# Twelve 256 KB loads of the opening issued as three loads of 1 MB

**Trace summary.** The page is one execution under the profiler, slowest core; times in us unless marked ns, Lnnn a source line. Parts: engine busy times, 40 slices in busy tenths (PEclk is TensorE's granted clock), DMA queues, the critical chain, the costliest instruction groups (busy, mean ns, idle before and its releaser), DMA issues.

```text
span 729.2 us, 11463 instructions
## 1 busy us (share of the span) xinstructions
PE 719.8 (99%) x3624; PEld 609.4 (84%) x3624; DVE 471.2 (65%) x839; ACT 485.3 (67%) x1330; POOL 384.4 (53%) x331
## 2 busy tenths in 40 slices
PE   8999999999999999999999999999999999999998
PEld 7887788888888888888888888888878888888876
DVE  5877766655565665556566555556787976768731
ACT  6889887667677775767787576767868644443231
POOL 3756565445465562546565354434688645444343
PEclk9999999999999999999999999999999999999999
DMA  8504342232343322333332333122554123222231
GB/s 315 165 15 145 117 142 90 87 102 88 102 131 112 106 72 87 116 89 122 119 104 90 111 92 108 53 73 80 172 173 127 37 94 102 73 87 61 70 131 58
DMA packets 70428, 76.86 MB, mean 105 GB/s; under 512 B 7904, under 2 KB 42080, under 8 KB 70368
## 3 DMA queue, kind: packets, MB, share of 16 engines
q1 hardware_dynamic: 70080, 75.86, 32.9%
q10 hardware_dynamic: 288, 0.26, 0.1%
HBM read 57.21 MB, written 18.87 MB: 104 GB/s over the span
## 4 chain that ended last, share of the span: by engine, by line
PE 88%; ACT 5%; POOL 2%; DVE 2%; DMA 1%; issue 1%; SPq 0%; ACTq 0%; DVEq 0%; POOLq 0%
PE bank L506 27%; PE bank L507 27%; PE bank L508 27%; PE bank L588 6%; ACT prob L919 1%; ACT prob L927 1%; DMA q_rot<-in_ctx_t 1%; ACT swap L906 1%; PE bank L525 1%; ACT swap L905 1%; POOL wo_lo L1468 1%; DMA pt_raw<-p_scratch 0%; ACT prob L854 0%; DVE acc L1425 0%; POOL pt_lo L1468 0%
## 5 line engine op out<-in xcount | busy, mean ns | idle before, releaser
L1504 POOL TENSOR_TENSOR q_rot<-rope_c,rope_s 128x512 f32<-128x512 f32 x64 | 82.8, 1293 | 169.2 <-DVE rope_s L1216 169.2
L1211 DVE TENSOR_TENSOR rope_c<-bank,tables 128x512 f32<-128x512 f32 x80 | 55.4, 692 | 148.2 <-ACT swap L906 148.2
L905 ACT ACTIVATE swap<-bank 64x512 f32<-64x512 f32 x80 | 47.7, 596 | 110.8 <-PE bank L508 110.5
L506 PE MATMUL bank<-xn_hi,wq_hi 128*128 128x512 f32 x256 | 102.4, 400 | 0.5 <-DVE xn_lo L1121 0.3
L507 PE MATMUL bank<-xn_lo,wq_hi 128*128 128x512 f32 x256 | 100.0, 391 | 0.0
L506 PE MATMUL bank<-wo_hi,ot_hi 128*128 128x512 f32 x256 | 99.9, 390 | 0.0
L508 PE MATMUL bank<-xn_hi,wq_lo 128*128 128x512 f32 x256 | 99.7, 390 | 0.0
L508 PE MATMUL bank<-wo_hi,ot_lo 128*128 128x512 f32 x256 | 99.7, 389 | 0.0
L507 PE MATMUL bank<-wo_lo,ot_hi 128*128 128x512 f32 x256 | 99.6, 389 | 0.0
L919 ACT ACTIVATE prob<-bank,nmax 128x128 f32<-128x128 f32 x256 | 89.9, 368 | 1.4 <-DVE nmax L1235 1.3
L927 ACT ACTIVATE prob<-prob,rinv 128x128 f32<-128x128 f32 x240 | 77.0, 394 | 12.6 <-DVE rinv L1239 12.5
(11 more groups left out here) (202 smaller groups left out, 1798.8 us busy)
## 6 DMA issues: line engine op xcount, KB each, us to landing
p_scratch<-turned SPq DMA_DIRECT2D x64, 256.0 KB, 2.0
pt_raw<-p_scratch SPq DMA_DIRECT2D x256, 64.0 KB, 2.0
raw<-in_w_ffn SPq DMA_DIRECT2D x55, 256.0 KB, 2.8
raw<-in_wq SPq DMA_DIRECT2D x32, 256.0 KB, 2.8
raw<-in_wo SPq DMA_DIRECT2D x32, 256.0 KB, 2.9
raw<-in_wk SPq DMA_DIRECT2D x8, 256.0 KB, 2.7
acc<-in_x SPq DMA_DIRECT2D x8, 256.0 KB, 6.6
out<-acc SPq DMA_DIRECT2D x8, 256.0 KB, 2.1
```

Of the source, the lines that this page charges most:

```text
L506: pe.matmul(out_ps, lh, rh, start=first, stop=False)
L905: act.activation(swap[0:P // 2, n % 2, :], ps[P // 2:P, :], ACT.Copy)
L1211: dve.tensor_tensor(heads(rope_c[:, n % 2, :]), heads(ps_rope[n % 2][:, :]), over_heads(cos_k if unit[2] == 0 else cos_q), ALU.mult).then_ ...
L1504: pool.tensor_tensor(rotated(unit), rope_c[:, n % 2, :], rope_s[:, n % 2, :], ALU.add).then_inc(rot_ok, 1)
```

**Timings so far.**

| what | before |
|---|---|
| median of 3 runs | 731.52 us |
| the profiled execution's own time | 730.97 us |
| its span | 729.2 us |
| TensorE matmul busy | 719.8 us (99%) |
| TensorE weight load busy | 609.4 us (84%) |
| ScalarE / VectorE / GpSimd busy | 485.3 / 471.2 / 384.4 us |
| DMA moved, mean | 76.86 MB, 105 GB/s |
| granted TensorE clock | 1.0 |

**Reference program.**

```python
q = rope(layernorm(x) @ wq)        # 32 heads of 128
k = rope(ctx @ wk); v = ctx @ wv   # 8 key/value heads of 128
w = softmax(where(mask, q k^T / sqrt(128), -1e9))
x = x + tanh(g_xattn) * ((w v) @ wo)
h = silu(layernorm(x) @ W_gate.T) * (layernorm(x) @ W_up.T)
x = x + tanh(g_ffn) * (h @ W_down.T)
```

**Patch.** Rows 0 to 3 of x, contexts 4 to 7, and rows 4 to 7 of x are each loaded by one DMA with one semaphore, in the places of the list where four DMAs stood. Contexts 1 to 3 stay single. ScalarE's splits of contexts 4 to 7 and VectorE's statistics wait on the semaphore of the whole group.

```diff
-            x_in = [sem(f"x_in{b}") for b in range(B)]
-            c_in = [sem(f"c_in{b}") for b in range(B)]
+            x_in = [sem(f"x_in{half}") for half in range(2)]
+            c_in = [sem(f"c_in{b}") for b in range(HALF + 1)]
...
-            def load_x(b):
-                sp.dma_start(acc[:, b, :], x[b]).then_inc(x_in[b], 16)
+            def load_x(half):
+                rows = slice(half * HALF, (half + 1) * HALF)
+                sp.dma_start(acc[:, rows, :], x[rows].rearrange("b s d -> s b d")).then_inc(x_in[half], 16)
...
-            for b in range(HALF):
-                load_x(b)
-            for b in range(HALF, B):
-                load_c(b)
+            load_x(0)
+            sp.dma_start(q_rot[:, 1, :, :], ctx_t[HALF:].rearrange("b p k r -> p b (k r)")).then_inc(c_in[HALF], 16)
             sp.dma_start(tables[:, :, :], rope.rearrange("n p r -> p n r")).then_inc(tables_in, 16)
             for h in range(HPG):
                 load_w(("q", 0, h))
-            for b in range(HALF, B):
-                load_x(b)
+            load_x(1)
...
             def split_c(b):
-                act.wait_ge(c_in[b], 16)
+                act.wait_ge(c_in[min(b, HALF)], 16)
...
                 if total < B:
-                    dve.wait_ge(x_in[b], 16)
+                    dve.wait_ge(x_in[b // HALF], 16)
```

**After the run.** Change in run time: +0.29%.

The kernel after takes 733.70 us (median of 7 runs, 733.09 to 734.51) against 731.08 us before (7 runs, 730.29 to 732.52). The ratio is 1.0029, with a 95% interval of 1.0016 to 1.0042: slower by about 2.1 us by the ratio, 2.6 us by the medians. The profiled execution took 733.54 us, its span (first to last instruction) is 731.0 us, 1.8 us longer than before.

The account below looks back on a forecast made before the run. The prediction took the kernel to be bound by the loads where the change acts, DMA engines 9 tenths busy. Losses of 0.4, 0.2 and 0.3 us summed to 0.9 us slower; it predicted 732.3 us, range 730.9 to 734.0.

Parts of the forecast that it names:

- the first: GpSimd's rest of context 4, for which TensorE waits, ready at about 16.2 us instead of 15.82: 0.4 us lost.
- the second: VectorE's rest of context 5 comes behind the late v results of row 2: perhaps 0.2 us more.
- the third: ScalarE, up to 2 us late, gives rows 2 and 3 of x just after their transposes' time, 22.71 us: 0.3 us more.
- The term that was mis-sized: Contexts' group load: lands at about 14.3 us, 0.4 us gain allowed for, so ScalarE resumes 1.6 us later.
- The gain: DMA queue: filling the 321 and 333 GB/s slices up to 380 brings later loads forward by perhaps 0.4 us.
- The step that was wrong: Statistics of x, on VectorE: claimed to have room in both halves, with no loss counted for them.
- The rival: TensorE, in the experiments: its lower granted clock, not the waits for whole groups, costs the time; no chance given.

**Why the direction was right and the size was not.**

**Main cause.** Joining four loads makes their first user wait for the fourth, and here three engines that go through their lists in order stand ahead of TensorE's v products of contexts 4 and 5. The product of context 4 started 1.59 us late (17.41 us against 15.82), because the low part of context 4, the rest that GpSimd makes of it, came late; a second wait of 0.54 us, at 30.75 us, brought TensorE to 2.06 us, and nothing was added after it. Joining rows 0 to 3 of x alone cost 0.20% (interval 0.09 to 0.32), joining contexts 4 to 7 alone 0.17% (0.05 to 0.28), all three groups 0.29% (0.16 to 0.42). The intervals are too wide to tell 0.29 from the sum of the two, but the traces show why the two need not add up: both delays end at the same instruction, GpSimd's low part of context 4. Single 256 KB loads with the same waits cost 0.17% (0.07 to 0.27), so more than half of the loss, by the middle values, needs no 1 MB transfer.

**What held.** The forecast was 0.8 us slower, with a 0.9 us sum; about 2.1 us were measured by the ratio. The time is within the stated range, but of the three outcomes that had chances it is the one given 0.30 (slower by over 0.2%), not the one given 0.62 (within 0.2%). The mechanism of the forecast was that ScalarE splits context 4 late, that GpSimd's low part and then TensorE follow, and that fewer issues save nothing. All of that is in the trace: DMA engines 9 tenths busy as before, ScalarE standing 3.45 us for the group, TensorE late at context 4. Of its three terms the first, 0.4 us at context 4, was 1.59; the second, 0.2 us for the low part of context 5, did not come (TensorE's product of it is 1.59 us late too, with no wait of its own); the third, 0.3 us for ScalarE's lateness at the transposes of rows 2 and 3 of x, did not show there (they came 1.59 us late, no more than context 4's product), but further on, as the wait at 30.75 us that made TensorE 0.47 us later.

**The term that was mis-sized.** The group of contexts was taken to land at 14.3 us, with 0.4 us gained by a fuller queue (12.73 us and 2.1 us less 0.4 give 14.4). ScalarE took it up at 15.35 us, 2.6 us late instead of 1.6, and TensorE's product of context 4 was 1.59 us late instead of 0.4. The gain did not come: the DMA rate between 5 and 10 us, in slices of 1.25 us, was 280 to 342 GB/s, against 321 to 368 before. Why the group landed later still is open. With contexts 4 to 7 alone joined ScalarE took them up at 14.46 us, near the forecast; with single loads and the same waits at 15.68 us, and there the rate was 258 to 357 GB/s, so a low rate and a late landing do not need 1 MB transfers.

**The step that was wrong.** The prediction said that the statistics of x have room in both halves. For rows 0 to 3 they have none. Before, VectorE took row 0's statistics at 11.37 us without a wait; after, it waited 1.24 us, until 12.58, for all four rows. GpSimd's layernorm scale of rows 0 and 1 waits for these statistics and stands ahead of context 4's low part in GpSimd's list. That was so before the change too: ScalarE had split context 4 by 13.36 us, and GpSimd began the low part at 14.47 us, behind the scale. With x alone joined TensorE stood 2.09 us there although every context came singly. With GpSimd's two operations exchanged in that kernel this wait vanished and the span fell from 730.7 to 729.8 us (729.2 before), the median span of all runs from 1.75 to 0.7 us above before; the time itself (0.15%, interval 0.06 to 0.24) does not show the difference clear of noise. The 0.6 us left stand with a wait for context 5, whose low part VectorE makes behind the same statistics. With the exchange made in the kernel with all three groups nothing came back (0.32%, interval 0.20 to 0.45), since the contexts hold the same instruction until nearly the same time. So it is luck that the step left out cost little on top: its wait ended within 0.3 us of the one that was foreseen (15.74 and 15.98 us).

**The rival.** After the change TensorE's granted clock was 0.50 (1.2 GHz) from 8.7 to 12.1 us, behind two waits of 0.72 and 0.57 us, and the products before context 4 took 1.5 us longer. No run shows that this cost time here. With x alone joined, and with contexts alone joined, the loss came at a clock of 1.00. With zero products put into the two waits the clock stayed at 1.00 there and TensorE stood 2.17 us for context 4, but the clock fell behind that wait instead, and the kernel took 0.48% more than before (0.33 to 0.63). In the kernel after, the slow stretch lay ahead of a wait that was there anyway: an estimate from these 1.5 us is that at full clock TensorE would have come to context 4 by so much earlier and waited for the same low part.

**On pages.** The Trainium skill, "DMA: Bandwidth & Descriptors", Rules for kernel authors, asks for at least 1 MiB per DMA for maximum bandwidth. The traces here show no gain by that rule: from 15 to 20 us the rate was 389 GB/s before and 384 after. The same page of the Trainium skill says, under Anatomy of one DMA and of GpSimd's own path, that the semaphore can't fire until the last byte has landed. These loads are issued by SyncE, and the trace agrees in that no row of x was taken up before 12.58 us.

**Open.** Whether the 1 MB transfers add to the waits: 0.29% against 0.17% for single loads with the same waits, in overlapping intervals; the median spans, 2.8 against 1.7 us above before, hint at some 1 us. Rows 4 to 7 of x joined alone were not tried; VectorE shows no wait for them (24.06 us). Why the kernel with zero products is slower still is not known either, beyond the 1.5 us that the slow stretch from 19.3 to 22.7 us cost its profiled execution.

**What to carry to other kernels.**

Here, with the DMA queue already full, joining loads bought no bandwidth, and the price was that the first user started when the last piece had landed (ScalarE 2.6 us late, TensorE 1.59). Follow each joined load to its first user and then down that engine's list: what stands behind the waiting instruction is late too, though it needs none of the data. When two groups delay the same instruction, undo both before you expect time back.

**What the runs showed of the hardware.**

A halved TensorE clock for 3.4 us showed no cost where TensorE would have waited anyway: of six runs of the kernel with all three groups and GpSimd's two operations exchanged, the four at a mean clock of 0.998 had spans of 731.4 to 732.1 us, the two at 1.00 had 732.1 and 732.5. Where no wait follows it costs: in the execution with zero products, half clock from 19.3 to 22.7 us made TensorE 1.5 us later. In the kernel before, 5 of 50 runs were below 0.999; their spans' median was 730.7 us against 729.0 for the others.

SyncE's issues slowed down behind the two 1 MB loads: the four loads of wq that follow took 4.41 us to issue (4.50 and 4.30 in the two other kernels with these loads), 1.93 us before and 2.15 us with single loads that are waited for as a group. They were through at 11.08 us all the same, 11.53 before.
